# High parts of the later pairs' projection weights: ScalarE instead of GpSimd

## The chip, the cores and the metric

The kernel runs on the 8 NeuronCores of one Trainium2 chip; every core runs the same program on its own share. The metric is the device time of one execution, in microseconds (us), which is that of the slowest core; lower is better. The engines are TensorE (PE), VectorE (DVE), ScalarE (ACT), GpSimd (POOL) and SyncE (SP), which here issues the transfers.

## What is computed

A transformer block with modulated layer norms: attention with 16 causal heads over 4 sequences of 1024 tokens and 1024 features, then a linear layer with routed low rank updates. The part at hand is the attention's projections and products:

```python
h = _layernorm(x, axis=-1) * (1 + ca) + sa
q = split_heads(x @ Wq.T)
k = split_heads(x @ Wk.T)
v = split_heads(x @ Wv.T)
scores = jnp.einsum('bhqd,bhkd->bhqk', q, k)
scores = jnp.where(causal, scores, -jnp.inf)
attn = jax.nn.softmax(scores / jnp.sqrt(jnp.float32(D)), axis=-1)
ctx = jnp.einsum('bhqk,bhkd->bhqd', attn, v)
return ctx @ Wo.T + bo
```

The modulation vectors `sa`, `ca`, `ga`, ... are products of `silu(c)` with a 1024 x 6144 matrix.

## The kernel before

**Work per core.** A core takes half the query tiles of one sequence, for all heads. Heads are treated two at a time, in 8 pairs. The large matmuls take operands of the type float32r (fp32r in the rows); each operand is split into a high and a low part and a product is the sum of three: high by high, low by high, high by low. Splitting a tensor means one copy into the reduced type (the high part) and one subtraction (input minus high, the low part).

**Slots.** Each pair n goes through `SLOTS` = 11 slots. In slot j TensorE computes the scores of unit j (a unit is one head and one query tile, 8 units, 256 to 1024 keys wide), then transposes the probabilities of unit j - 2 into one of two banks `psT` (`transposes`), then in even slots from 4 on makes a context product for two units (`context`), and fills the rest with matmuls of the projections (`project`). A projection half (`unit` 0: queries, 1 and 2: keys, 3 and 4: values) has `ZMM` = 24 matmuls. `PLAN` places them: values of pair n in slots 0 to 2, then queries of pair n + 1 in 3 and 4, keys of pair n + 1 in 5 to 9. Some of the first matmuls of slot 0 stand ahead of the slot's scores: `FIRST_COVER` (20) for pair 0, `LATER_COVER` (18) for the others; what is left of the slot's part follows later in the slot. In the last pair the second value half (unit 4) starts in slot 0 with `FIRST_V` = 16 matmuls and goes on in slot 1 from number 16.

**The chain of a unit.** VectorE takes the row maximum (`negmax`, line 790), ScalarE the exponential into `Pb` (line 657), VectorE inverts the sum and normalises `Pb` in place (line 800: 256, 512, 768, 1024 wide by unit), TensorE transposes, ScalarE copies the high part `PT_hi` (line 669), VectorE subtracts for `PT_lo` (line 808). Values, queries and keys have the same high and low pair of instructions (`Vs` lines 711 and 835, `Qs` and `Ks` lines 703, 826, 829). Each engine works in program order; per slot VectorE's order is: inverse, row maximum, context sum, normalise unit j - 1, low parts of unit j - 2, low parts of values or keys, then in slots 0, 2, 4 and 6 one step of the sum for the late modulation vectors (`late_sum`, lines 849 and 851, from `late_w`).

**The weights.** `W_in` has two buffers of 128x1024, loaded by SP in the order queries, keys, values of each pair (`load_w`). `W_hi` and `W_lo` have one place for each of the three parts. For every part `split_w` on GpSimd waits for the load and for the last matmul that used the old weights (`z_done`), writes `W_hi` as a product with ones (line 397), and then `W_lo` as a difference (line 402). The first two parts of pair 0 get their high part from ScalarE (line 727). SP loads a buffer again once the low part made from it is there (`w_ready`). Value weights are split after slot 2 of the pair before their use, query weights after slot 4 and key weights after slot 9 of the pair before that.

Of the kernel before, what the change touches and what calls it, by code (L numbers as in the profile page):

```python
# [22 lines left out]
ACT = mybir.ActivationFunctionType  # L23
# [10 lines left out]
PAIRS = H // 2  # L34
# [36 lines left out]
ZUNITS = len(UNIT_OF)  # L71
# [3 lines left out]
LAST_UNIT_OF = (0, 2, 4)  # L75
FIRST_V = 16
FIRST_COVER = 20
LATER_COVER = 18
# [3 lines left out]
assert all(sum(counts) == ZMM for _, counts in PLAN.values())  # L82

LATE_SLOTS = (0, 2, 4, 6)


WO_PLAN = {3: (0, 1), 4: (2, 3), 5: (4, 5), 6: (6,), 7: (7,)}
# [10 lines left out]
AHEAD_WORDS = 6 * KT * P + KT * (E + NAG)  # L98
STEPS_PER_VECTOR = KT // len(LATE_SLOTS)
assert len(LATE) * STEPS_PER_VECTOR == PAIRS  # L100
# [25 lines left out]
def ending(n, slot):  # L126

    for pair, unit, _, end in parts_of(n, slot):
        if end == ZMM:
            return pair, unit  # L130
    return None
# [7 lines left out]
def val(n, per, count):  # L139

    return n * per + count
# [26 lines left out]
def attention_phase(nc, x, c, wearly, wlate, wqkv, wo, w, lb, other_limit, mod_cols, identf, ones, ctxT, Wo, wo_at, ahead,  # L168
# [5 lines left out]
    with ExitStack() as ctx:  # L174
# [12 lines left out]
        W = [sb("W_hi", [P, 3, KT, P], F32R), sb("W_lo", [P, 3, KT, P], F32R)]  # L187
        W_in = sb("W_in", [P, 2, KT, P])
# [45 lines left out]
        def psum(name, shape):  # L234
# [24 lines left out]
        w_in, whi_done, w_ready = [sem("w_in0"), sem("w_in1")], sem("whi_done"), sem("w_ready")  # L259
        z_done, zs_done, qkhi_done, qklo_done, qx_done = (  # L260
            sem("z_done"), sem("zs_done"), sem("qkhi_done"), sem("qklo_done"), sem("qx_done"))
# [11 lines left out]
        def late_slice(n, slot):  # L273

            return n * len(LATE_SLOTS) + LATE_SLOTS.index(slot)

# [23 lines left out]
        def _(sp):  # L300
# [43 lines left out]

            load_late(0, LATE_SLOTS[0])
            load_late(0, LATE_SLOTS[1])
            for n in range(PAIRS):
# [29 lines left out]
        @block.gpsimd  # L377
        def _(pool):

            pool.memset(identf[:, :], 0.0).then_inc(consts_a, 1)  # L380
            pool.memset(ident16[:, :], 0.0).then_inc(consts_a, 1)
            pool.memset(ones[:, :], 1.0).then_inc(consts_a, 1)
            pool.iota(mask_i[:, :], pattern=[[1, 2 * P]], base=0, channel_multiplier=-1).then_inc(consts_ready, 1)
            pool.wait_ge(consts_a, 3)
            pool.affine_select(out=identf[:, :], in_=identf[:, :], compare_op=ALU.not_equal, fill=1.0,
                               base=0, pattern=[[-1, P]], channel_multiplier=1).then_inc(consts_ready, 1)
            pool.affine_select(out=ident16[:, :], in_=ident16[:, :], compare_op=ALU.not_equal, fill=1.0,
                               base=0, pattern=[[-1, P]], channel_multiplier=1).then_inc(consts_ready, 1)

            def split_w(pair, part):  # L390
                n = 3 * pair + part
                pool.wait_ge(w_in[n % 2], 16 * (n // 2 + 1))
                if pair:

                    pool.wait_ge(z_done, val(pair - 1, ZUNITS, LAST_UNIT_OF[part] + 1))
                if pair or part == 2:
                    pool.tensor_tensor(out=W[0][:, part, :, :], in0=W_in[:, n % 2, :, :],  # L397
                                       in1=ones[:, 0:1].rearrange("p (a b) -> p a b", a=1).broadcast_to([P, KT, P]),
                                       op=ALU.mult).then_inc(whi_done, 1)

                pool.wait_ge(whi_done, n + 1)
                pool.tensor_tensor(out=W[1][:, part, :, :], in0=W_in[:, n % 2, :, :],  # L402
                                   in1=W[0][:, part, :, :].bitcast(F32), op=ALU.subtract).then_inc(w_ready, 1)

            for part in range(3):
                split_w(0, part)
            for k in range(KT - 1):

                pool.wait_ge(lnhi_done, k + 1)
                pool.tensor_tensor(out=hT[1][:, k, :], in0=Pb[:, k % 2, :], in1=hT[0][:, k, :].bitcast(F32),  # L410
                                   op=ALU.subtract).then_inc(lnlo_done, 1)
            for pair in range(1, PAIRS):
                for part in range(3):
                    split_w(pair, part)
            for t in range(2):
                split_context_lo(pool, t, clo_done)
            for k in range(KT):
                pool.wait_ge(wo_hi, k + 1)
                pool.tensor_tensor(out=Wo_lo[:, k, :], in0=Wo_in[:, k, :], in1=Wo_hi[:, k, :].bitcast(F32),
                                   op=ALU.subtract).then_inc(wo_lo, 1)  # L420
            pool.wait_ge(wo_lo, KT)

        @block.tensor
        def _(pe):
# [190 lines left out]
            for n in range(PAIRS):  # L615
                for j in range(SLOTS):
                    parts = parts_of(n, j)
                    if j == 0:

                        pair, unit, lo, hi = parts[0]  # L620
                        covered = LATER_COVER if n else FIRST_COVER
                        project(pair, unit, lo, covered)
                        parts = [(pair, unit, covered, hi)] if covered < hi else []
                    if j < UNITS:
                        scores(n, j)
                    if j == 1:
                        v_transposes(n, 0)
                    if 2 <= j < UNITS + 2:
                        transposes(n, j - 2)
                    if j == 3:  # L630
                        v_transposes(n, 1)
                    if n == PAIRS - 1 and j == SLOTS - 2:
                        late_columns(len(LATE) - 1)
                    if j >= 4 and j % 2 == 0:
                        context(n, (j - 4) // 2)
                    if j == 0 and n and n % STEPS_PER_VECTOR == 0:
                        late_columns(n // STEPS_PER_VECTOR - 1)
                    for part in parts:
                        project(*part)
                    if n == PAIRS - 1:  # L640
                        for part in OUT_PLAN.get(j, ()):
                            output_projection(*part)
# [6 lines left out]
        def _(act):  # L649
# [30 lines left out]
            def copy_z(pair, unit):  # L680
                act.wait_ge(z_done, val(pair, ZUNITS, unit + 1))

                if unit == 0:
                    if pair:
                        act.wait_ge(vt_done, val(pair, 2, 0))
                elif pair == 0 and unit == V0:
                    act.wait_ge(mask_ready, 2)
                elif unit <= QK:
                    act.wait_ge(qklo_done, val(pair, 2 * QK, 2 * unit))
                else:  # L690
                    act.wait_ge(vt_done, val(pair, 2, 1))
                act.activation(Zs[:, :], psZ[:, :] if pair else first_bank[unit], ACT.Copy  # L692
                               ).then_inc(zs_done, 1)
# [20 lines left out]
            def context_hi(i):  # L714
# [5 lines left out]
                act.wait_ge(ctx_done, val(PAIRS - 1, GROUPS, 0 if i < 2 else GROUPS - 1))  # L720
                act.activation(c_hi[:, tiles, pairs, :], ctxT[:, tiles, pairs, :], ACT.Copy).then_inc(chi_done, 1)

            act.wait_ge(c_loaded, 16)
            act.activation(c_exp[:, :], c_in[:, :], ACT.Exp, scale=-1.0).then_inc(c_exp_done, 1)
            def first_w_hi(part):
# [21 lines left out]
            for unit in range(QK):  # L747
                qk_hi(0, unit)
            copy_z(0, V0)

            for n in range(PAIRS):
                for j in range(SLOTS):
                    if j in GROUP_SLOTS[:-1]:
                        context_lo(n, GROUP_SLOTS.index(j))
                    if 2 <= j < UNITS + 2:
                        pt_hi(n, j - 2)
                    if j < UNITS:
                        exps(n, j)
                    if j in (1, 3):
                        v_hi(n, j // 2)  # L760
                    if j == GROUP_SLOTS[-1]:
                        context_lo(n, GROUPS - 1)
                    ended = ending(n, j - 1) if j else None
                    if ended and ended[1] < QK:
                        qk_hi(*ended)
                    if n == 0 and j == 1:
                        copy_z(0, V0 + 1)
                    elif ending(n, j) and not (n == 0 and j == 0):
                        copy_z(*ending(n, j))
                    if n == PAIRS - 1:  # L770
                        for k in WO_PLAN.get(j, ()):
                            act.wait_ge(wo_in[k // 2], 16)
                            act.activation(Wo_hi[:, k, :], Wo_in[:, k, :], ACT.Copy).then_inc(wo_hi, 1)
                        if j in CONTEXT_SLOTS:
                            context_hi(CONTEXT_SLOTS.index(j))
# [799 lines left out]
```

## Time and profile before

| | |
|---|---|
| time, median of 3 runs | 593.97 us (593.46 to 595.03) |
| the profiled execution | 594.86 us, span of its slowest core (0) 593.1 us |
| spans of cores 0 to 7 | 593.1, 584.6, 592.2, 584.3, 590.5, 583.1, 581.8, 592.3 us |
| busy share of the span, core 0 | PE 87%, DVE 71%, ACT 41%, POOL 29% |
| 22 weight copies of line 397 | 42.0 us of GpSimd, 1910 ns each |
| 24 low parts of line 402 | 57.4 us of GpSimd, 2395 ns each |

The span runs from the first to the last instruction of a core. Busy time of an engine that others don't wait for costs nothing; the pairs run from about 90 us to 478 us, and what counts there is which engine is waited for. The rows that carry the argument stand in a section of their own below.

### The profile page before, as it was taken

To read this page: it belongs to the slowest core of one execution; us is meant where nothing else is said; L and a number is where in the kernel's file an instruction comes from. 1 tells how busy PE (TensorE), PEld (TensorE's weight loads), DVE (VectorE), ACT (ScalarE), POOL (GpSimd) and SP (SyncE) were. 2 spreads that over 40 slices of the span, in tenths; PEclk is the share of its full clock that TensorE was granted. 3 is DMA by queue.
4 is the path that set the end of the run, shared out by engine and by line. 5 is a ranking of instruction groups with operands and counts; after the bars stand their busy time and mean duration, and the time that the engine had idled before them with its cause. 6 is when DMAs were issued, how large, how long until landed. Compare 5 with 4: busy or idle time off the path is not lost. (4 is left out here: it accounts for less than half of the span.)

```text
span 593.1 us, 7436 instructions; the slowest of 8 cores (581.8 to 593.1 us)
## 1 busy us (share of the span) xinstructions
PE 517.4 (87%) x2723; PEld 431.1 (73%) x2723; DVE 420.8 (71%) x762; ACT 243.0 (41%) x460; POOL 169.5 (29%) x84
## 2 busy tenths in 40 slices
PE   0357796999999999999999999999966969699995
PEld 0246684887888788788887787888755846499995
DVE  4899855866874885785776777585378269968864
ACT  1155362554553553463444445445276144132220
POOL 1343445212502412322222222200059154200220
PEclk9968898999999999999999999999977998799998
DMA  7957216242142242241241142212099050110001
GB/s 228 323 192 233 51 22 192 76 138 72 72 141 72 72 142 72 72 142 43 85 120 74 54 121 76 70 36 72 5 248 350 21 217 16 35 35 2 37 36 71
DMA packets 15141, 61.35 MB, mean 103 GB/s; under 512 B 2176, under 2 KB 2560, under 8 KB 13056
## 3 DMA queue, kind: packets, MB, share of 16 engines
q1 hardware_dynamic: 15104, 60.87, 32.2%
q8 instruction: 22, 0.36, 0.3%
q14 instruction: 15, 0.12, 0.1%
HBM read 54.57 MB, written 2.10 MB: 96 GB/s over the span
## 5 line engine op out<-in xcount | busy, mean ns | idle before, releaser
L504 PE MATMUL psX<-hT_hi,W_hi 128*128 128x512 f32 x280 | 114.9, 410 | 0.7 <-ACT Zs L692 0.7
L504 PE MATMUL psX<-hT_lo,W_hi 128*128 128x512 f32 x281 | 110.8, 394 | 0.0
L504 PE MATMUL psX<-hT_hi,W_lo 128*128 128x512 f32 x281 | 110.8, 394 | 0.0
L397 POOL TENSOR_TENSOR W_hi<-W_in,ones 128x1024 fp32r<-128x1024 f32 x22 | 42.0, 1910 | 218.7 <-PE psX L504 205.3
L669 ACT ACTIVATE PT_hi<-psT 128x512 fp32r<-128x512 f32 (+1 forms) x96 | 47.0, 525 | 64.9 <-PE psT L469 64.5
L469 PE MATMUL psT<-identf,Pb 128*128 128x128 f32 x320 | 51.1, 288 | 15.0 <-DVE Pb L800 10.5
L402 POOL TENSOR_TENSOR W_lo<-W_in,W_hi 128x1024 fp32r<-128x1024 f32 x24 | 57.4, 2395 | 22.3 <-ACT W_hi L727 20.6
L808 DVE TENSOR_TENSOR PT_lo<-psT,PT_hi 128x512 fp32r<-128x512 f32 (+1 forms) x96 | 54.2, 591 | 11.0 <-ACT PT_hi L669 10.9
L504 PEld LDWEIGHTS psX<-hT_hi,W_lo 128*128 128x128 f32 x281 | 53.1, 189 | 11.3
L504 PEld LDWEIGHTS psX<-hT_hi,W_hi 128*128 128x128 f32 x280 | 53.2, 190 | 9.9 <-ACT Zs L692 1.1
L504 PEld LDWEIGHTS psX<-hT_lo,W_hi 128*128 128x128 f32 x281 | 53.4, 190 | 8.9
L790 DVE TENSOR_REDUCE negmax<-psB 128x1 f32<-128x512 f32 (+1 forms) x32 | 30.5, 954 | 35.4 <-PE psB L454 35.4
L469 PEld LDWEIGHTS psT<-identf,Pb 128*128 128x128 f32 x320 | 37.0, 146 | 25.4 <-DVE Pb L800 18.0
L800 DVE TENSOR_SCALAR Pb<-Pb,rinv 128x256 f32<-128x256 f32 (+1 forms) x64 | 53.1, 830 | 0.3
L488 PE MATMUL psPV<-PT_hi,Vs 128*128 128x256 f32 x192 | 49.2, 291 | 1.8 <-DVE Vs L835 1.8
L489 PE MATMUL psPV<-PT_lo,Vs 128*128 128x256 f32 x192 | 46.8, 289 | 0.0
L692 ACT ACTIVATE Zs<-psX 128x512 f32<-128x512 f32 x35 | 20.9, 598 | 62.2 <-PE psX L504 62.2
L488 PEld LDWEIGHTS psPV<-PT_hi,Vs 128*128 128x128 f32 x192 | 38.4, 200 | 4.9 <-issue 3.5
L851 DVE SCALAR_TENSOR_TENSOR mod_acc<-late_w,c_silu,mod_acc 128x1024 f32<-128x1024 f32 x28 | 39.3, 1402 | 2.8 <-DMA late_w<-in_wlate 2.6
L790 DVE TENSOR_REDUCE negmax<-psA 128x1 f32<-128x256 f32 (+1 forms) x32 | 21.7, 679 | 24.2 <-PE psA L454 24.2
L657 ACT ACTIVATE Pb<-psA,negmax 128x256 f32<-128x256 f32 (+1 forms) x32 | 22.1, 690 | 40.9 <-DVE negmax L790 40.9
L489 PEld LDWEIGHTS psPV<-PT_lo,Vs 128*128 128x128 f32 x192 | 38.6, 201 | 0.0
(256 smaller groups left out, 1063.3 us busy)
## 6 DMA issues: line engine op xcount, KB each, us to landing
late_w<-in_wlate SPq DMA_DIRECT2D x32, 512.0 KB, 5.3
W_in<-in_wqkv SPq DMA_DIRECT2D x24, 512.0 KB, 5.7
early_w<-in_wearly SPq DMA_DIRECT2D x8, 1024.0 KB, 6.7
Ww_in<-in_w SPq DMA_DIRECT2D x4, 1160.0 KB, 16.5
xn<-in_x SPq DMA_DIRECT2D x8, 512.0 KB, 10.3
Qx<-Qs SPq DMA_DIRECT2D x16, 256.0 KB, 3.7
Wo_in<-in_wo SPq DMA_DIRECT2D x4, 1024.0 KB, 15.0
xt<-in_x SPq DMA_DIRECT2D x4, 512.0 KB, 11.9
```

Of the source, the lines that this page charges most:

```text
L397: pool.tensor_tensor(out=W[0][:, part, :, :], in0=W_in[:, n % 2, :, :], in1=ones[:, 0:1].rearrange("p (a b) -> p a b", a=1).broadcast_to([ ...
L402: pool.tensor_tensor(out=W[1][:, part, :, :], in0=W_in[:, n % 2, :, :], in1=W[0][:, part, :, :].bitcast(F32), op=ALU.subtract).then_inc(w_ ...
L469: last = pe.transpose(psT[i % 2][:, t * P:(t + 1) * P], Pb[:, u % 2, (k0 + t) * P:(k0 + t + 1) * P], identf[:, :])
L488: pe.matmul(psPV[:, q], v, hi[:, k, q], start=k == 0, stop=False)
L489: last = pe.matmul(psPV[:, q], v, lo[:, k, q], start=False, stop=k == tiles - 1)
L504: last = pe.matmul(out, weight, moving, start=i == 0, stop=i == ZMM - 1)
L657: act.activation(Pb[:, u % 2, 0:width], psS[u % 2][:, 0:width], ACT.Exp, bias=negmax[:, u:u + 1], accum_out=rowsum[:, u:u + 1]).then_inc(e ...
L669: act.activation(hi[:, k0:k0 + nk, q:q + P], psT[i % 2][:, 0:nk * P].rearrange("p (k q) -> p k q", q=P), ACT.Copy).then_inc(pthi_done, 1)
L790: dve.tensor_reduce(negmax[:, u:u + 1], psS[u % 2][:, 0:key_tiles(u) * P], AX.X, ALU.max, negate=True).then_inc(max_done, 1)
L800: dve.tensor_scalar(Pb[:, u % 2, 0:width], Pb[:, u % 2, 0:width], rinv[:, u:u + 1], None, ALU.mult).then_inc(norm_done, 1)
L808: dve.tensor_tensor(lo[:, k0:k0 + nk, q:q + P], psT[i % 2][:, 0:nk * P].rearrange("p (k q) -> p k q", q=P), hi[:, k0:k0 + nk, q:q + P].bit ...
L851: ins = dve.scalar_tensor_tensor(out=acc[:, :], in0=late_w[:, i % 2, :], scalar=c_silu[:, k:k + 1], in1=acc[:, :], op0=ALU.mult, op1=ALU.add)
```

## The change

ScalarE makes the high part of every part of the weights of pairs 1 to 7 (`later_w_hi`). For pair 1's queries and keys this stands ahead of the loop over pairs. The other copies stand at the end of three slots, by `HI_SLOTS`: in slot 3 the values of pair n + 1, in slot 5 the queries and in slot 10 the keys of pair n + 2. The copy waits for the load and for `z_done`, as `split_w` did. GpSimd's `split_w` keeps its wait for the load, makes the high part only for the third part of pair 0, and otherwise waits for ScalarE's copy and subtracts. The bound `covered` of the first projection part in slot 0 is now at most the part's own end.

```diff
+HI_SLOTS = {3: (1, 2), 5: (2, 0), 10: (2, 1)}
...
             def split_w(pair, part):
                 n = 3 * pair + part
                 pool.wait_ge(w_in[n % 2], 16 * (n // 2 + 1))
-                if pair:
-
-                    pool.wait_ge(z_done, val(pair - 1, ZUNITS, LAST_UNIT_OF[part] + 1))
-                if pair or part == 2:
+                if part == 2 and pair == 0:
...
-                        covered = LATER_COVER if n else FIRST_COVER
+                        covered = min(hi, LATER_COVER) if n else FIRST_COVER
...
+            def later_w_hi(pair, part):
+                n = 3 * pair + part
+                act.wait_ge(w_in[n % 2], 16 * (n // 2 + 1))
+
+                act.wait_ge(z_done, val(pair - 1, ZUNITS, LAST_UNIT_OF[part] + 1))
+                act.activation(W[0][:, part, :, :], W_in[:, n % 2, :, :], ACT.Copy).then_inc(whi_done, 1)
+
...
             copy_z(0, V0)
+            for part in range(2):
+                later_w_hi(1, part)
...
                         copy_z(*ending(n, j))
+                    if j in HI_SLOTS and n + HI_SLOTS[j][0] < PAIRS:
+                        later_w_hi(n + HI_SLOTS[j][0], HI_SLOTS[j][1])
```

ScalarE before, from the exponential of slot 3 of a middle pair to the exponential of slot 5; in brackets the semaphores that an instruction waits on:

```order
L657 ACTIVATE Pb,rowsum<-psB,negmax 128x1024 [waits tp_done,max_done]
L711 ACTIVATE Vs<-psPV 128x8x64 [waits pv_done,vt_done]
L669 ACTIVATE PT_hi_85<-psT 128x4x128 [waits pv_done,tp_done]
L669 ACTIVATE PT_hi_85<-psT 128x2x128 [waits pv_done,tp_done]
L657 ACTIVATE Pb,rowsum<-psA,negmax 128x256 [waits tp_done,max_done]
L692 ACTIVATE Zs<-psX 128x512 [waits vt_done,z_done]
L678 ACTIVATE ctx_lo<-psPV 64x256 [waits ctx_done,pv_done]
L669 ACTIVATE PT_hi_85<-psT 128x4x128 [waits pv_done,tp_done] x2
```

ScalarE with the change, the same place:

```order
L657 ACTIVATE Pb,rowsum<-psB,negmax 128x1024 [waits tp_done,max_done]
L711 ACTIVATE Vs<-psPV 128x8x64 [waits pv_done,vt_done]
L728 ACTIVATE W_hi<-W_in 128x1024 [waits z_done,w_in1]
L669 ACTIVATE PT_hi_85<-psT 128x4x128 [waits pv_done,tp_done]
L669 ACTIVATE PT_hi_85<-psT 128x2x128 [waits pv_done,tp_done]
L657 ACTIVATE Pb,rowsum<-psA,negmax 128x256 [waits tp_done,max_done]
L692 ACTIVATE Zs<-psX 128x512 [waits vt_done,z_done]
L678 ACTIVATE ctx_lo<-psPV 64x256 [waits ctx_done,pv_done]
L669 ACTIVATE PT_hi_85<-psT 128x4x128 [waits pv_done,tp_done] x2
```

Behind the high part of the values of slot 3 and ahead of the transposed probabilities of slot 4 stands a copy of weights, whose line 728 is that of the changed kernel.

GpSimd before, from the first low part of pair 0's weights to those of pair 1's queries (`hT` is the normalised input):

```order
L402 TENSOR_TENSOR W_lo<-W_in,W_hi 128x1024 [waits whi_done,w_in0]
L402 TENSOR_TENSOR W_lo<-W_in,W_hi 128x1024 [waits whi_done,w_in1]
L397 TENSOR_TENSOR W_hi<-W_in,ones 128x1024 [waits w_in0]
L402 TENSOR_TENSOR W_lo<-W_in,W_hi 128x1024 [waits whi_done]
L410 TENSOR_TENSOR hT_lo<-Pb,hT_hi 128x1024 [waits lnhi_done] x7
L397 TENSOR_TENSOR W_hi<-W_in,ones 128x1024 [waits z_done,w_in1]
L402 TENSOR_TENSOR W_lo<-W_in,W_hi 128x1024 [waits whi_done]
```

GpSimd with the change:

```order
L402 TENSOR_TENSOR W_lo<-W_in,W_hi 128x1024 [waits whi_done,w_in0]
L402 TENSOR_TENSOR W_lo<-W_in,W_hi 128x1024 [waits whi_done,w_in1]
L397 TENSOR_TENSOR W_hi<-W_in,ones 128x1024 [waits w_in0]
L402 TENSOR_TENSOR W_lo<-W_in,W_hi 128x1024 [waits whi_done]
L410 TENSOR_TENSOR hT_lo<-Pb,hT_hi 128x1024 [waits lnhi_done] x7
L402 TENSOR_TENSOR W_lo<-W_in,W_hi 128x1024 [waits whi_done,w_in1]
L402 TENSOR_TENSOR W_lo<-W_in,W_hi 128x1024 [waits whi_done,w_in0]
```

The products with ones are gone from the row; the low parts follow each other, each behind the semaphore of ScalarE's copy.

TensorE in slot 0 of the last pair, as a difference, between the matmuls of the second value half and the scores of unit 0:

```order
 L504 MATMUL psX<-hT_hi,W_lo 128x512
 L504 MATMUL psX<-hT_hi,W_hi 128x512
-L504 MATMUL psX<-hT_lo,W_hi 128x512
-L504 MATMUL psX<-hT_hi,W_lo 128x512
 L451 MATMUL psA<-Ks_81,Qs_79 128x256
 L452 MATMUL psA<-Ks_81,Qx_80 128x256
```

Two matmuls, those with the numbers 16 and 17, stood there and stand again in slot 1; with the change they stand in slot 1 alone.

## Rows read from the trace of the kernel before

**Rows 1.** the page, part 1: busy time, share of the span, instructions of each engine.

```profile
PE 517.4 (87%) x2723; PEld 431.1 (73%) x2723; DVE 420.8 (71%) x762; ACT 243.0 (41%) x460; POOL 169.5 (29%) x84
```

**Rows 2.** busy time by stretches: the last slots of pair 0's time and pair 2's time.

```profile
99.30:145.60 46.30, 45.05 (x239) 37.15 (x239) 34.52 (x55) 21.47 (x45) 11.94 (x6) 0.94 0.30 96
...
191.50:237.40 45.90, 45.31 (x250) 37.08 (x249) 33.71 (x52) 21.88 (x45) 12.87 (x6) 1.00 0.30 92
```

**Rows 3.** TensorE in time, slot 4 of pair 2: start, length, instruction, idle before.

```profile
199.43 0.28 PE L451 MATMUL psA<-Ks,Qs 128*128 128x256 f32 x1
...
199.94 1.03 PE L469 MATMUL psT<-identf,Pb 128*128 128x128 f32 x6
201.23 0.35 PE L488 MATMUL psPV<-PT_hi,Vs 128*128 128x256 f32 x1 [0.25 <-DVE Vs L835]
...
202.17 0.45 PE L504 MATMUL psX<-hT_hi,W_hi 128*128 128x512 f32 x1
```

**Rows 4.** VectorE in time, pair 2: slots 4, 8 and 10.

```profile
197.16 2.73 DVE L800 TENSOR_SCALAR Pb<-Pb,rinv 128x768 f32<-128x768 f32 x1
...
201.40 0.74 DVE L800 TENSOR_SCALAR Pb<-Pb,rinv 128x1024 f32<-128x1024 f32 x1
202.06 1.01 DVE L808 TENSOR_TENSOR PT_lo<-psT,PT_hi 128x512 fp32r<-128x512 f32 x2
...
217.52 0.60 DVE L800 TENSOR_SCALAR Pb<-Pb,rinv 128x768 f32<-128x768 f32 x1
...
228.05 2.84 DVE L829 TENSOR_TENSOR Ks<-Zs,Ks 64x512 fp32r<-64x512 f32 x2 [0.24 <-ACT Ks L703]
```

**Rows 5.** GpSimd in time, pair 2: low parts of value and of key weights.

```profile
197.07 2.39 POOL L402 TENSOR_TENSOR W_lo<-W_in,W_hi 128x1024 fp32r<-128x1024 f32 x1
...
227.23 2.40 POOL L402 TENSOR_TENSOR W_lo<-W_in,W_hi 128x1024 fp32r<-128x1024 f32 x1
```

**Rows 6.** ScalarE in time: slots 3, 4 and 6 of pair 2, slot 0 of pair 3.

```profile
198.38 0.59 ACT L711 ACTIVATE Vs<-psPV 128x512 fp32r<-128x512 f32 x1
200.63 0.88 ACT L669 ACTIVATE PT_hi<-psT 128x512 fp32r<-128x512 f32 x2 [1.67 <-PE psT L469]
...
210.38 0.39 ACT L669 ACTIVATE PT_hi<-psT 128x256 fp32r<-128x256 f32 x1 [1.27 <-PE psT L469]
...
232.07 0.47 ACT L657 ACTIVATE Pb<-psA,negmax 128x256 f32<-128x256 f32 x1 [3.40 <-DVE negmax L790]
```

**Rows 7.** ScalarE's copy of weights, all instructions of line 727: min/median/max ns.

```profile
L727 ACT ACTIVATE W_hi<-W_in x2: 1056/1056/1057, 21.4 to 22.5; 128x1024 fp32r<-128x1024 f32 x2
```

**Rows 8.** TensorE in time, end of pair 2: projection, then first scores of pair 3.

```profile
230.49 0.39 PE L504 MATMUL psX<-hT_lo,W_hi 128*128 128x512 f32 x1
230.71 0.39 PE L504 MATMUL psX<-hT_hi,W_lo 128*128 128x512 f32 x1
230.95 0.39 PE L451 MATMUL psA<-Ks,Qs 128*128 128x256 f32 x1
```

**Rows 9.** TensorE in time, pair 0, slots 2 and 4.

```profile
97.23 0.44 PE L469 MATMUL psT<-identf,Pb 128*128 128x128 f32 x2 [3.17 <-DVE Pb L800]
...
106.35 0.28 PE L451 MATMUL psA<-Ks,Qs 128*128 128x256 f32 x1
...
108.55 0.44 PE L504 MATMUL psX<-hT_hi,W_hi 128*128 128x512 f32 x1
```

**Rows 10.** VectorE in time, pair 0: core 0, and last row core 1.

```profile
95.50 0.76 DVE L849 TENSOR_SCALAR mod_acc<-late_w,c_silu 128x1024 f32<-128x1024 f32 x1 [3.74 <-DMA late_w<-in_wlate]
...
100.77 3.04 DVE L851 SCALAR_TENSOR_TENSOR mod_acc<-late_w,c_silu,mod_acc 128x1024 f32<-128x1024 f32 x1
...
92.75 0.75 DVE L849 TENSOR_SCALAR mod_acc<-late_w,c_silu 128x1024 f32<-128x1024 f32 x1 [2.02 <-DMA late_w<-in_wlate]
```

**Rows 11.** GpSimd's last low part of the weights: core 0, then core 1.

```profile
384.27 2.39 POOL L402 TENSOR_TENSOR W_lo<-W_in,W_hi 128x1024 fp32r<-128x1024 f32 x1
...
381.28 2.39 POOL L402 TENSOR_TENSOR W_lo<-W_in,W_hi 128x1024 fp32r<-128x1024 f32 x1
```


## What the change does to the time: the prediction

> **What bounds the kernel now.** I read the page's busy shares first, then stretches, then TensorE, VectorE, GpSimd and ScalarE in order of time. TensorE has the largest share of the span, ScalarE and GpSimd much room [rows 1]. In the attention pairs it is plainly the bound: busy 45.31 of 45.90 us at full clock [rows 2]. So an edit there is worth only the idle time of TensorE that it removes, and what VectorE or GpSimd save in busy time is worth nothing by itself.
>
> Where does TensorE idle? In slot 4 of pair 2 the short scores start at 199.43 and the next projection at 202.17, 2.74 us, with a wait for the last value low part ahead of the context product at 201.23 [rows 3]. Behind this stands VectorE: normalising 128x768 probabilities took 2.73 us at 197.16, and 0.60 four slots later [rows 4]. Under the long one lies GpSimd's low part of the value weights, 197.07 to 199.46 [rows 5]; VectorE's instruction ended 0.43 after it. So the two do not run together: the one that starts second waits. The same 2.72 to 2.73 stands in pairs 1 to 6, not in pair 0. Two other places show it off TensorE's path: two key low parts take 2.84 us at 228.05 beside GpSimd's work from 227.23 [rows 4, 5], yet the scores that need them start 0.24 after the projection matmul ahead of them, the normal distance being 0.22 [rows 8].
>
> **The change, part by part.** *Gone:* 21 GpSimd copies, each some 1.9 us of GpSimd time. Nobody waited for them: for value weights the copy is made in slot 3 and used eight slots later.
>
> *Added:* 21 ScalarE copies. The same instruction in the same shape took 1.056 us [rows 7]. In slot 3 it comes behind the value copy that ends at 198.97, so it runs to about 200.05; ScalarE's next work started at 200.63 after 1.67 idle [rows 6] and, with TensorE not held, may want to start near 200.35: hidden. In slot 5 ScalarE had 1.27 idle before 210.38, in slot 10 and after 3.40 idle before 232.07 [rows 6]: hidden, with up to 0.3 us of delay to a high part in slot 6 that TensorE needs only in slot 8. Cost taken: nothing; if the cover is gone, it is the second rival's. The input and the freeing of the old weights that the copy waits for are several us old in each slot. SP loads the buffer again after the low part, which comes some 2 to 3 us later than now; these loads have tens of us.
>
> *Moved:* GpSimd's low part. For value weights it starts when ScalarE's copy ends, about 200.05, and no longer at 197.07. The 768 wide normalisation then runs freely, 197.16 to 197.76, 2.1 us earlier; the value low part follows ScalarE's value copy, to about 199.7, well before TensorE's context product. TensorE then needs 0.35 for three score matmuls, 0.59 for six transposes (0.10 each) and the 0.94 from 201.23 to 202.17 [rows 3]: 1.88, against 2.74. That is 0.86 saved. A lower bound is pair 0, where the normalisation is not held but VectorE is late for another reason: 106.35 to 108.55 is 2.20 [rows 9], so 0.54 saved. I take 0.8, near the free course, since the reason of pair 0 does not exist later. Six pairs (1 to 6): **4.8 us** (3.2 to 5.2).
>
> *What is late next:* the low part now lies on 200.05 to 202.45, and the 1024 wide normalisation, 0.74 long at 201.40 [rows 4], would be ready at about 200.4. It is held to about 203.2. The two low parts behind it (1.01) end near 204.2. TensorE wants both in slot 5, which it reaches at about 204.7 (205.54 in the old trace less 0.8). Slack 0.5 to 1.5 us; cost nothing. Between the waiting normalisation and the next row maximum stand these low parts and one sum with the modulation weights, so the row maximum of slot 5 comes perhaps 0.6 late; its probabilities are transposed two slots on. In slots 5 and 10 the shift takes GpSimd off the query and key low parts; TensorE did not wait for them: nothing.
>
> The Trainium skill, "SBUF — State Buffer", section on its two separate sides, says that GpSimd and VectorE take a shared port pair as an exclusive lock held for the whole instruction, and the loser fully blocks. That speaks against this edit as much as for it, since GpSimd keeps its two-input work: whatever VectorE does at 200 is held as long as what it did at 197. By the rule alone the long normalisation would be 2.4 us late at its new place; the row of 2.73 against 0.60 agrees with it.
>
> *Pair 0.* On core 0 the first sum with the modulation weights waits 3.74 us for its transfer, to 95.50 (core 1: 92.75) [rows 10], and TensorE idles 3.17 [rows 9]. The load of the next value weights is issued once the first low part is done. This is now 3 us later, so the modulation weights share the queues with less. They should land before 94; but GpSimd's second low part then lies on 92.1 to 94.5 and holds the sum: it ends near 95.25 and not 96.26, 1.0 us gained. Further on the sum of 3.04 us at 100.77, of a kind that takes 1.27 free, and a normalisation are no longer held: 0.25 for the transposes of slot 3, 0.25 in slot 4. Sum **1.5 us**. From below 0.25, if the transfer lands as before; from above 2.5: core 1, whose weights land in time, is 3.0 us ahead at the last low part [rows 11], 1.1 of it from before, so 1.9, and 0.5 for the holds.
>
> *Last pair.* The bound of the first projection part goes from 18 to 16 where the table says 16. The old kernel did products 16 and 17 twice; two matmuls go, at a distance of 0.22 to 0.24 [rows 8]: **0.45 us**, all on TensorE's path, with the loads of the output weights behind it.
>
> The sum is 4.8 + 1.5 + 0.45 = 6.75 us. The profiled execution took 594.86 (span 593.1 and 1.8 around it): 588.1 then. The median of the runs is 0.89 below that execution, so the forecast is 593.97 - 6.75 = **587.2**.
>
> **The rivals.** *The stall only moves.* The held 1024 wide normalisation makes TensorE wait in slot 5 for what it gained in slot 4. It needs the low part to end 1.5 us later than 202.45, or the low parts of slot 4 to be wanted earlier. For it: the hold is certain, and 0.5 us is the smallest slack. Against: the work it holds is wanted a slot later than what is held now. Then 0.45 and up to 0.3 remain: 593.3.
>
> *ScalarE becomes the wait (slower).* Its copies in slots 3 and 5 stand ahead of high parts of probabilities. Its spare of 1.67 and 1.27 us shrinks by what TensorE gains. If both copies reach TensorE in full, they cost 2 x 1.056 x 6 = 12.7 against 6.75: 600. It decides from where the spare falls below 1.06 and TensorE waits for the transposed bank. For it: slot 5 has 0.2 us left at best. Against: two banks alternate, and the context product follows two slots later.
>
> *Only the lower bounds hold:* 0.54 x 6 + 0.25 + 0.45 = 3.9: 590.0.
>
> *More comes in pair 0 and at the end.* Cores 0, 2, 4 and 7 span 590.5 to 593.1, the others 581.8 to 584.6. They landed late in pair 0 and have a granted clock of 0.94 there [rows 2]. If they lose neither, pair 0 gives 2.5, and their later loads come less far behind their neighbour's; with 5.2 in the pairs and 1 to 2 us at the end some 10 us: 584.
>
> **How the numbers follow.** The forecast 0.58, the lower bounds 0.14, more 0.15; these are faster by over 0.3% (below 592.2, about what a measurement can tell from no change): 0.87. The stall that only moves 0.08: the same. ScalarE as the wait 0.05: slower. The range takes in the lower bounds with 1 us to spare and the larger gain with 0.5: 583.5 to 591.0; out of it lie the last two and a tail of the larger gain, under 0.2.
>
> **What would show it.** In the changed trace the 768 wide normalisation takes 0.6 in pairs 1 to 6 and the 1024 wide one in slot 4 up to 2.8; TensorE goes from the slot's scores to the next projection in about 1.9; no wait stands ahead of slot 5's transposes; ScalarE's copies take 1.06 each; a pair is 0.8 us shorter; the first modulation sum on core 0 ends before 95.5. The prediction is wrong if TensorE's waits in slots 5 to 10 grow by more than 0.3 us a pair, or if the cores that are last now gain less than those that are first.

## The result, and the profile after

| | before | changed |
|---|---|---|
| median of the runs | 594.66 us (8 runs) | 586.29 us (7 runs) |
| profiled execution: span of the slowest core | 593.1 us | 585.8 us |
| spans of cores 0 to 7 | 593.1, 584.6, 592.2, 584.3, 590.5, 583.1, 581.8, 592.3 | 585.8, 575.9, 575.2, 581.2, 577.7, 584.1, 582.5, 582.7 |
| ratio to before | | 0.9872 [0.9855, 0.9889] |

The ratio is 7.6 us of 594.66. The forecast was 6.75 us and 587.2 us. The medians lie 8.4 us apart; the ratio, here and below, is taken without the executions in a slower state that some fall into whatever the kernel (608.37 us among the eight before), while the medians, in the table below too, can count them.

Busy shares and instructions of the changed kernel, core 0, to be held against [rows 1]:

```profile
PE 513.3 (88%) x2721; PEld 431.7 (74%) x2721; DVE 413.9 (71%) x762; ACT 263.8 (45%) x481; POOL 129.1 (22%) x63
```

TensorE is busy 4.1 us less, ScalarE 20.8 us more (21 instructions), GpSimd 40.4 us less. VectorE is busy 6.9 us less though it does the same work: that is, on balance, less time in which it was held.

TensorE in order of time, slot 4 of pair 2 (start, length, instruction), where [rows 3] went from 199.43 to 202.17:

```profile
197.11 0.28 PE L451 MATMUL psA<-Ks,Qs 128*128 128x256 f32 x1
...
197.46 0.82 PE L469 MATMUL psT<-identf,Pb 128*128 128x128 f32 x6
198.04 0.36 PE L488 MATMUL psPV<-PT_hi,Vs 128*128 128x256 f32 x1
...
198.99 0.45 PE L504 MATMUL psX<-hT_hi,W_hi 128*128 128x512 f32 x1
```

1.88 us from the scores to the next projection, 2.74 before, and no wait is left. VectorE there, against [rows 4]:

```profile
194.84 0.61 DVE L811 TENSOR_SCALAR Pb<-Pb,rinv 128x768 f32<-128x768 f32 x1
...
196.69 0.69 DVE L846 TENSOR_TENSOR Vs<-psPV,Vs 128x512 fp32r<-128x512 f32 x1 [0.64 <-ACT Vs L711]
...
198.00 2.67 DVE L811 TENSOR_SCALAR Pb<-Pb,rinv 128x1024 f32<-128x1024 f32 x1
200.59 1.01 DVE L819 TENSOR_TENSOR PT_lo<-psT,PT_hi 128x512 fp32r<-128x512 f32 x2
...
207.85 1.97 DVE L811 TENSOR_SCALAR Pb<-Pb,rinv 128x512 f32<-128x512 f32 x1
...
224.87 1.40 DVE L840 TENSOR_TENSOR Ks<-Zs,Ks 64x512 fp32r<-64x512 f32 x2 [0.24 <-ACT Ks L703]
228.32 0.42 DVE L801 TENSOR_REDUCE negmax<-psA 128x1 f32<-128x256 f32 x1 [2.05 <-PE psA L454]
```

The 768 wide normalisation takes 0.61 and not 2.73. The 1024 wide one behind it takes 2.67 and not 0.74, the 512 wide one of slot 6 1.97 and not 0.48, which was before:

```profile
211.87 0.48 DVE L800 TENSOR_SCALAR Pb<-Pb,rinv 128x512 f32<-128x512 f32 x1
```

The two key low parts take 1.40, not 2.84. (The 768 wide normalisations are called those of slots 4 and 8, where TensorE transposes their result; VectorE does them one slot earlier. The 1024 and 512 wide ones are named by VectorE's own slots, 4 and 6; their results are transposed in slots 5 and 7.) GpSimd and ScalarE:

```profile
197.74 2.38 POOL L402 TENSOR_TENSOR W_lo<-W_in,W_hi 128x1024 fp32r<-128x1024 f32 x1 [15.37 <-ACT W_hi L728]
207.15 2.40 POOL L402 TENSOR_TENSOR W_lo<-W_in,W_hi 128x1024 fp32r<-128x1024 f32 x1 [7.03 <-ACT W_hi L728]
226.72 2.39 POOL L402 TENSOR_TENSOR W_lo<-W_in,W_hi 128x1024 fp32r<-128x1024 f32 x1 [17.17 <-ACT W_hi L728]
```

```profile
196.54 1.06 ACT L728 ACTIVATE W_hi<-W_in 128x1024 fp32r<-128x1024 f32 x1
198.10 0.87 ACT L669 ACTIVATE PT_hi<-psT 128x512 fp32r<-128x512 f32 x2 [0.50 <-PE psT L469]
...
205.95 1.06 ACT L728 ACTIVATE W_hi<-W_in 128x1024 fp32r<-128x1024 f32 x1
207.20 0.39 ACT L669 ACTIVATE PT_hi<-psT 128x256 fp32r<-128x256 f32 x1 [0.19 <-PE psT L469]
...
225.51 1.06 ACT L728 ACTIVATE W_hi<-W_in 128x1024 fp32r<-128x1024 f32 x1
228.78 0.48 ACT L657 ACTIVATE Pb<-psA,negmax 128x256 f32<-128x256 f32 x1 [2.20 <-DVE negmax L801]
```

The value low part starts 0.14 after ScalarE's copy ends and now lies under the 1024 wide normalisation; the query low part (207.15) lies under the 512 wide one. ScalarE still waits 0.50, 0.19 and 2.20 us after its three copies: they are covered, in slot 6 narrowly. At the end of the pair TensorE passes from the projection to the first scores:

```profile
227.53 0.39 PE L504 MATMUL psX<-hT_hi,W_lo 128*128 128x512 f32 x1
227.76 0.28 PE L451 MATMUL psA<-Ks,Qs 128*128 128x256 f32 x1
227.87 0.28 PE L452 MATMUL psA<-Ks,Qx 128*128 128x256 f32 x1
```

The second score matmul starts 0.11 after the first; in [rows 8] the first stood at 230.95, and the second started 0.22 later:

```profile
231.17 0.28 PE L452 MATMUL psA<-Ks,Qx 128*128 128x256 f32 x1
```

The length of a pair can be read to 0.02 us from one instruction that comes once in each. It is the 768 wide normalisation of slot 4, in pair 1 and in pair 6, first before, then changed, both on core 0:

```profile
149.46 2.73 DVE L800 TENSOR_SCALAR Pb<-Pb,rinv 128x768 f32<-128x768 f32 x1
...
384.36 2.73 DVE L800 TENSOR_SCALAR Pb<-Pb,rinv 128x768 f32<-128x768 f32 x1
```

```profile
148.13 0.61 DVE L811 TENSOR_SCALAR Pb<-Pb,rinv 128x768 f32<-128x768 f32 x1
...
378.12 0.61 DVE L811 TENSOR_SCALAR Pb<-Pb,rinv 128x768 f32<-128x768 f32 x1
```

234.90 us for five pairs, 229.99 with the change. All eight cores agree within 0.1 us in either kernel, whatever their span. This stretch, and two within it, are the measure of what follows, since run times scatter by 1 to 2 us:

| kernel | time and ratio to before | pairs 1 to 6 | slot 4 to 8 | slot 8 to 4, pairs 1, 3, 5 | the same, pairs 2, 4 | pair 6 to 7 | ahead of pair 1 |
|---|---|---|---|---|---|---|---|
| before | 594.66 | 234.90 | 20.37 | 27.33 | 25.55 | 49.14 | 56.7 |
| changed | 586.29, 0.9872 | 229.99 | 19.50 | 27.21 | 25.43 | 47.83 | 55.3 |
| e1 | 594.13, 0.9991 | 234.90 | 20.38 | 27.33 | 25.55 | 48.70 | 57.1 |
| e2 | 587.10, 0.9859 | 230.59 | 19.50 | 27.33 | 25.53 | 47.82 | 55.4 |
| e3 | 591.91, 0.9975 | 233.48 | 20.37 (pair 4: 19.50) | 27.21 | 25.44 | 48.69 | 57.3 |
| e4 | 586.43, 0.9868 | 230.58 | 19.50 | 27.33 | 25.54 | 47.83 | 55.4 |
| e5 | 590.33, 0.9929 | 232.35 | 19.97 | 27.21 | 25.44 | 48.31 | 56.0 |
| e6 | 585.90, 0.9862 | 229.98 | 19.50 | 27.21 | 25.43 | 47.83 | 55.9 |
| e7 | 587.15, 0.9875 | 229.98 | 19.50 | 27.21 | 25.43 | 47.83 | 56.4 |
| e8 | 587.04, 0.9881 | 230.74 | 19.50 | 26.88 | 26.32 | 47.84 | 56.4 |
| e10 | 584.89, 0.9867 | 228.98 | 19.50 | 26.88 | 25.44 | 47.83 | 55.3 |
| e11 | 586.25, 0.9882 | 229.99 | 19.50 | 27.21 | 25.43 | 47.83 | 55.8 |

All in us. "Slot 4 to 8" goes from the 768 wide normalisation of slot 4 to that of slot 8 of a pair, "slot 8 to 4" on to the next pair, named by the pair it begins in; the sum over five pairs is the third column. "Ahead of pair 1" goes from the first row maximum to slot 4 of pair 1 and is a mean over eight cores of one execution, which differ among themselves by up to 4 us; the other columns hold for all cores within 0.2. In e8 it also holds the longer slot 0 of pair 1. e9 has another cover in each pair, so its pairs are told apart in the text.

Much of the spread in the last column is TensorE's granted clock, which differs from core to core in pair 0. From 90 to 110 us, cores 0 and 1, first before, then changed; the last numbers but two are the mean granted clock:

```profile
90.00:110.00 20.00, 15.10 (x70) 11.80 (x71) 13.21 (x22) 7.20 (x17) 7.32 (x4) 0.83 0.56 184
90.00:110.00 20.00, 15.39 (x87) 11.97 (x86) 14.57 (x25) 8.58 (x20) 7.63 (x4) 1.00 0.53 169
```

```profile
90.00:110.00 20.00, 15.96 (x75) 12.94 (x76) 12.61 (x23) 8.83 (x19) 6.97 (x3) 0.83 0.49 151
90.00:110.00 20.00, 16.52 (x92) 13.18 (x91) 15.65 (x29) 11.46 (x26) 5.64 (x3) 1.00 0.47 161
```

A mean of 0.83 is 1.2 GHz, the lower of the two levels, for about a third of the stretch. Before, the stretch ahead of pair 1 took 57.7 us on the four cores with 0.83 and 56.1 on the two with 1.00; with the change it took 56.5 on the three with 0.83 and 54.6 on the two with 1.00. Like against like the change gains 1.2 and 1.6 us there. What decides which core gets the low clock is not shown: ahead of their first transposes, TensorE had idled 1.75 us on core 1 of the changed kernel (1.00) and 1.72 on core 4 (0.83).

### The profile page after: what moved, and what is told of

It reads as the page before. It is cut to its first block and busy times, and to the rows that moved or that the text cites. A ratio compares the mean times of both kernels' runs of the same rounds, so it can differ in the third digit from the quotient of the medians.

```text
span 585.8 us, 7453 instructions; the slowest of 8 cores (575.2 to 585.8 us)
## 1 busy us (share of the span) xinstructions
PE 513.3 (88%) x2721; PEld 431.7 (74%) x2721; DVE 413.9 (71%) x762; ACT 263.8 (45%) x481; POOL 129.1 (22%) x63
## 5 line engine op out<-in xcount | busy, mean ns | idle before, releaser
L402 POOL TENSOR_TENSOR W_lo<-W_in,W_hi 128x1024 fp32r<-128x1024 f32 x24 | 57.1, 2381 | 275.5 <-ACT W_hi L728 254.1
L469 PE MATMUL psT<-identf,Pb 128*128 128x128 f32 x320 | 49.7, 286 | 13.7 <-DVE Pb L811 9.1
L811 DVE TENSOR_SCALAR Pb<-Pb,rinv 128x256 f32<-128x256 f32 (+1 forms) x64 | 59.5, 930 | 0.3
L692 ACT ACTIVATE Zs<-psX 128x512 f32<-128x512 f32 x35 | 20.9, 598 | 63.7 <-PE psX L504 63.7
L657 ACT ACTIVATE Pb<-psB,negmax 128x512 f32<-128x512 f32 (+1 forms) x32 | 28.9, 904 | 15.3 <-DVE negmax L801 15.3
```

The lines of the kernel that those rows point to most:

```text
L469: last = pe.transpose(psT[i % 2][:, t * P:(t + 1) * P], Pb[:, u % 2, (k0 + t) * P:(k0 + t + 1) * P], identf[:, :])
L657: act.activation(Pb[:, u % 2, 0:width], psS[u % 2][:, 0:width], ACT.Exp, bias=negmax[:, u:u + 1], accum_out=rowsum[:, u:u + 1]).then_inc(e ...
L811: dve.tensor_scalar(Pb[:, u % 2, 0:width], Pb[:, u % 2, 0:width], rinv[:, u:u + 1], None, ALU.mult).then_inc(norm_done, 1)
```

## The experiments

Theory A: the gain is where the value low part lies in time; whatever GpSimd and ScalarE do besides is of no weight. Theory B: the gain is GpSimd work taken away, copy by copy.

**e1, the covered line alone.**

```diff
-                        covered = LATER_COVER if n else FIRST_COVER
+                        covered = min(hi, LATER_COVER) if n else FIRST_COVER
```

> The kernel before with the one line on the covered matmuls of slot 0, so without the two doubled matmuls of the last pair; all weight copies stay on GpSimd. Both theories: 0.45 us less than before, 594.2 against 594.7; normalising 128x768 in slot 4 stays at 2.73 us in pairs 1 to 6; from that instruction of pair 6 to that of pair 7 it takes 0.45 us less than the 49.14 of before.

594.13 us, ratio 0.9991 [0.9968, 1.0014]. By time alone nothing can be told. By the trace the stretch from pair 6 to pair 7 falls from 49.14 to 48.70 and nothing else in the pairs moves: 0.44 us for the two matmuls.

**e2, ScalarE copies value weights only.**

```diff
-HI_SLOTS = {3: (1, 2), 5: (2, 0), 10: (2, 1)}
+HI_SLOTS = {3: (1, 2)}
...
+    return (pair, part) == (0, 2) or (pair > 0 and part < 2)
...
-                if part == 2 and pair == 0:
+                if on_pool(pair, part):
+                    if pair:
+                        pool.wait_ge(z_done, val(pair - 1, ZUNITS, LAST_UNIT_OF[part] + 1))
...
-            for part in range(2):
-                later_w_hi(1, part)
```

The line with `return` is that of `on_pool`, which says what copies GpSimd makes; they count on a semaphore of their own.

> The changed kernel with only the value weights copied by ScalarE (slot 3); the copies of query and key weights go back to GpSimd, right after their matmuls, with a semaphore of their own. Theory A (the gain is the later start of the value low part, which no longer holds the normalisation of slot 4): 0.86 in each of six pairs, 0.45 for the doubled matmuls and about 0.5 in pair 0, some 588.5; the normalisation takes 0.6. Theory B (the gain is GpSimd time taken away, each copy alike): a third of it, some 591.8.

587.10 us, ratio 0.9859 [0.9814, 0.9904], as the changed kernel within the interval. Slot 4 to 8 has the whole 0.87; slot 8 to 4 stays at 27.33. Five pairs take 4.3 us less than before, of the 4.9 us of the changed kernel. Seven copies of 21 bring nearly all: B falls.

**e3, ScalarE copies query and key weights only.**

```diff
-HI_SLOTS = {3: (1, 2), 5: (2, 0), 10: (2, 1)}
+HI_SLOTS = {5: (2, 0), 10: (2, 1)}
...
+    return part == 2
...
-                if part == 2 and pair == 0:
+                if on_pool(pair, part):
+                    if pair:
+                        pool.wait_ge(z_done, val(pair - 1, ZUNITS, LAST_UNIT_OF[part] + 1))
```

> The complement: query and key weights copied by ScalarE (ahead of the loop, slots 5 and 10), the value weights copied by GpSimd right after slot 2 as before. Theory A: the normalisation of slot 4 is held for 2.1 us again; what remains is 0.45, 0.11 a pair at the first scores of a pair and some 1 us in pair 0, about 592.5. Theory B: two thirds of the gain, about 589.4.

591.91 us, ratio 0.9975 [0.994, 1.001]. 14 of the 21 copies bring 0.11 a pair, at the first scores, as theory A has it, and the 0.44. One pair makes an exception that tells more than the rule, on all eight cores: in pair 4 the normalisation of slot 4 took 0.61. VectorE and GpSimd on core 0, first pair 2, then pair 4:

```profile
194.88 2.40 POOL L416 TENSOR_TENSOR W_lo<-W_in,W_hi 128x1024 fp32r<-128x1024 f32 x1
...
288.61 2.61 POOL L416 TENSOR_TENSOR W_lo<-W_in,W_hi 128x1024 fp32r<-128x1024 f32 x1
```

```profile
194.97 2.73 DVE L825 TENSOR_SCALAR Pb<-Pb,rinv 128x768 f32<-128x768 f32 x1
...
288.35 0.61 DVE L825 TENSOR_SCALAR Pb<-Pb,rinv 128x768 f32<-128x768 f32 x1
```

In pair 2 GpSimd's subtraction starts 0.09 ahead and VectorE pays 2.1 us. In pair 4 VectorE starts 0.26 ahead; then GpSimd's 2.40 becomes 2.61 and VectorE pays nothing. That pair's stretch from slot 4 to 8 is 19.50, as in the changed kernel. Why GpSimd's copy stands 0.3 us later in this pair stays open.

**e4, no later copies on ScalarE at all; GpSimd only waits longer with the value weights.** This is the kernel before, with the line of e1 and two lines more.

```diff
                     pool.wait_ge(z_done, val(pair - 1, ZUNITS, LAST_UNIT_OF[part] + 1))
+                    if part == 2:
+                        pool.wait_ge(vhi_done, val(pair - 1, 2, 2))
```

> The kernel before, with the covered line, in which ScalarE copies no later weights; GpSimd only waits with the value weights until ScalarE has made the value high part of slot 3, and then copies and subtracts as before. Theory A: most of the gain without ScalarE: 0.86 a pair, 0.45 for the matmuls, about 589; the 768 wide normalisation takes 0.6, the 1024 wide one up to 2 us more than its 0.74. Theory B: nothing but the 0.45, 594.2.

586.43 us, ratio 0.9868 [0.9825, 0.9911]; slot 4 to 8 is 19.50. GpSimd and VectorE in slot 4 of pair 2, core 0:

```profile
195.21 1.90 POOL L399 TENSOR_TENSOR W_hi<-W_in,ones 128x1024 fp32r<-128x1024 f32 x1 [17.21 <-ACT Vs L713]
197.18 2.74 POOL L404 TENSOR_TENSOR W_lo<-W_in,W_hi 128x1024 fp32r<-128x1024 f32 x1
```

```profile
193.23 0.61 DVE L802 TENSOR_SCALAR Pb<-Pb,rinv 128x768 f32<-128x768 f32 x1
...
196.40 1.26 DVE L802 TENSOR_SCALAR Pb<-Pb,rinv 128x1024 f32<-128x1024 f32 x1
```

The same gain without moving any work to another engine. What is missing against the changed kernel is 0.12 a pair, the key weights' part. The time lies 2.6 us below the expected 589: the expectation had left out pair 0, where this kernel gains as the changed one does (55.4 ahead of pair 1).

**e5, ScalarE's value copy one slot earlier.**

```diff
-HI_SLOTS = {3: (1, 2), 5: (2, 0), 10: (2, 1)}
+HI_SLOTS = {2: (1, 2), 5: (2, 0), 10: (2, 1)}
```

> The changed kernel with ScalarE's copy of the value weights at the end of slot 2, not 3; every engine does the same work. Theory A (where the value low part lies decides): it then starts some 2.4 us earlier, again under the 768 wide normalisation of slot 4, which takes about 2.4 us; TensorE's wait of slot 4 comes back for the larger part, 0.4 to 0.6 a pair, about 589.5. Theory B (GpSimd's work taken away decides): as the changed kernel, 586.3.

590.33 us, ratio 0.9929 [0.9907, 0.9951]. Every engine has the changed kernel's work, and more than half of the loss of slot 4 is back, as theory A has it: 0.47 of 0.87 us a pair. VectorE and GpSimd, core 0:

```profile
192.88 2.33 DVE L811 TENSOR_SCALAR Pb<-Pb,rinv 128x768 f32<-128x768 f32 x1
```

```profile
192.40 2.40 POOL L402 TENSOR_TENSOR W_lo<-W_in,W_hi 128x1024 fp32r<-128x1024 f32 x1 [11.98 <-ACT W_hi L728]
```

**e6, pair 1's query and key weights on GpSimd again.**

```diff
-                if part == 2 and pair == 0:
+                if on_pool(pair, part):
...
+    return (pair, part) in ((0, 2), (1, 0), (1, 1))
...
-            for part in range(2):
-                later_w_hi(1, part)
```

> The changed kernel, but the query and key weights of pair 1 are copied by GpSimd, as before, and not by ScalarE ahead of the loop. If the later load of the next value weights is what brings the first modulation weights earlier on the cores that waited most: about 1 us of the gain of pair 0 goes on those cores, 587.3. If not: 586.3, the stretch from the first row maximum to slot 4 of pair 1 unchanged.

585.90 us, ratio 0.9862 [0.9808, 0.9916]. The first modulation sum starts 2.9 us after the first row maximum (mean of the cores), 2.1 in the changed kernel and 2.7 before: the transfer does land later. The stretch ahead of pair 1 is 55.9 against 55.3, but five cores have the clock of 0.83 here and three in the changed kernel. On cores with that clock it is 56.9 against 56.5, on cores with 1.00 it is 54.0 against 54.6. So no more than 0.4 us hangs on the later load, where the prediction had 1.0. The time of landing itself has some weight: among the five cores of this run with 0.83, the one whose sum starts soonest, at 2.4 us, takes 56.3, the others, at 3.3 to 3.8, take 56.5 to 57.4.

**e7, every ScalarE copy twice.**

```diff
+                act.activation(W[0][:, part, :, :], W_in[:, n % 2, :, :], ACT.Copy).then_inc(extra, 1)
+                act.wait_ge(extra, n - 2)
                 act.activation(W[0][:, part, :, :], W_in[:, n % 2, :, :], ACT.Copy).then_inc(whi_done, 1)
```

> The changed kernel with each of the 21 copies on ScalarE made twice, 2.1 us instead of 1.06; the second lies behind the first. ScalarE then reaches the high parts of slots 4 and 6 some 0.5 and 0.9 us late. If TensorE has slack there as forecast: 586.5. If ScalarE becomes the wait: 1.4 us a pair, about 594.5.

587.15 us, ratio 0.9875 [0.9824, 0.9925], and 229.98 us over five pairs. ScalarE on core 0:

```profile
197.73 1.06 ACT L731 ACTIVATE W_hi<-W_in 128x1024 fp32r<-128x1024 f32 x1
198.70 0.85 ACT L670 ACTIVATE PT_hi<-psT 128x512 fp32r<-128x512 f32 x2
...
207.15 1.06 ACT L731 ACTIVATE W_hi<-W_in 128x1024 fp32r<-128x1024 f32 x1
208.11 0.37 ACT L670 ACTIVATE PT_hi<-psT 128x256 fp32r<-128x256 f32 x1
```

It goes from the second copy to the high part with no idle time left; against the start of slot 4 the high parts come some 0.5 and 0.8 us later, and a pair is no longer for it. So ScalarE had 1.06 us more to spare in each of the three slots. GpSimd's low parts start later too, and hold neither the 1024 wide normalisation (0.75) nor the 512 wide one (0.48).

**e8, 24 covered matmuls.** The wait of TensorE ahead of the first value transposes of a pair was left; could it be covered?

```diff
-LATER_COVER = 18
+LATER_COVER = 24
```

> The changed kernel with all 24 matmuls of the first value half ahead of the first scores of a pair (18 before): the key low parts are now ready 1.4 us earlier relative to TensorE or not, the scores come later. If the wait of 0.27 us ahead of the first value transposes can be covered so: 0.25 in each of seven pairs, about 584.6. If the scores' chain was what needed the cover at 18: TensorE waits in slot 2, above 587.

587.04 us, ratio 0.9881 [0.984, 0.9923]. Both answers at once: ahead of pairs 2, 4 and 6, which begin with the column sums of the modulation, 0.34 us is gained; ahead of pairs 3 and 5 0.89 is lost.

**e9, a number for each pair.**

```diff
-LATER_COVER = 18
+COVERS = {1: 19, 2: 24, 3: 21, 4: 22, 5: 15, 6: 20, 7: 18}
```

> The changed kernel with another number of covered matmuls in slot 0 of each pair: pairs 1 to 6 have 19, 24, 21, 22, 15 and 20 instead of 18 (the last pair keeps its 16). Read from the trace, from the 768 wide normalisation of slot 8 of a pair to that of slot 4 of the next: with 24 ahead of every pair's scores this was 26.87 against 27.22 for pairs 2, 4 and 6 (which begin with the column sums of the modulation) and 26.32 against 25.43 for pairs 3 and 5. If the cover ends the wait for the copy of the first value half: pair 2 as there, pairs 4 and 6 in between; pair 3 with 21 between 25.43 and 26.32. If the chain of scores wants them early: pair 5 with 15 no longer than 25.43.

585.35 us, one run beside 593.22. The stretch is 26.88 into pair 2 (24) and 27.20 into pairs 4 (22) and 6 (20): only all 24 gain, and the expectation that these two would lie in between is missed. Into pair 3 (21) it is 25.63, into pair 5 (15) 25.44.

**e10, 24 for the pairs that gain.**

```diff
-                        covered = min(hi, LATER_COVER) if n else FIRST_COVER
+                        covered = min(hi, LATER_COVER if n % 2 else 24) if n else FIRST_COVER
```

> The changed kernel with 24 covered matmuls in pairs 2, 4 and 6 and 18 in the others: 0.34 us in each of three pairs, 1.0 us, some 585.3; the stretches from slot 8 to slot 4 of the next pair are 26.88 for these three pairs and 25.43 for the others.

584.89 us, ratio 0.9867 [0.984, 0.9893]; five pairs take 228.98 us. By the trace this is 1.0 us faster than the changed kernel on every core. By run time the two cannot be told apart, and they were not timed against each other.

**e11, the value low part after both normalisations.**

```diff
                 pool.wait_ge(whi_done, n + 1)
+                if pair and part == 2:
+                    pool.wait_ge(norm_done, val(pair - 1, UNITS, 4))
```

> The changed kernel with one wait more on GpSimd: its value low part also waits until VectorE has normalised the 1024 wide unit of slot 4, so that neither normalisation is held. If the hold of the 1024 wide one costs TensorE nothing, as forecast: nothing changes, 229.98 us over five pairs, 586.3. If it costs: up to 0.11 a pair less.

586.25 us, ratio 0.9882 [0.9854, 0.9911], 229.99 us over five pairs: to 0.02 us the changed kernel. The hold of up to 2 us on the 1024 wide normalisation costs nothing.

## Why the prediction was right, and where it was not

**The value low part, 4.8 forecast.** Right in its mechanism: e4 and e5 only shift the split of the value weights in time, e4 on GpSimd alone, and gain or lose with where the low part comes to lie. The size was low: slot 4 gives 0.87 in each of six pairs, 5.2 us, and the prediction had worked out 0.86 and then took 0.8 for caution toward pair 0. The free course was the right bound.

**The key weights, forecast at nothing.** This step failed. It read from two starts 0.24 apart that the scores did not wait. The delay shows one place later: the second score matmul started 0.22 after the first where 0.11 is free. Without GpSimd beside the key low parts this goes, 0.11 to 0.12 a pair in each of the five stretches from slot 8 to slot 4 between pairs 1 and 6 (e2 lacks it, e3 has it), 0.6 us.

**Pair 0, 1.5 forecast.** The size holds: 1.2 us on cores with a granted clock of 0.83, 1.6 with 1.00. Over the runs the stretch ahead of pair 1 is 57.0 in the three kernels whose value weights GpSimd splits right after slot 2 (before, e1, e3) and 55.3 to 56.4, mean 55.7, in the changed kernel, e2, e4 to e7, e10 and e11, 1.3 us less. But the size is luck, for the main cause was wrong, and this is the step that failed most plainly: 1.0 of the 1.5 was put down to the later load of weights, which lets the modulation weights land sooner. On core 0 it went as told: the first sum ends at 95.13, with 95.25 forecast. Over the cores it does not. They start this sum 0.6 us sooner on the mean, but it is then held, 0.75 becoming 0.79 to 1.58, and it ends only 0.2 us sooner after the first row maximum. The runs agree: where the load is later (changed, e3, e5, e8 to e11) the sum ends 3.5 us after the first row maximum on the mean, and where it is not (before, e1, e2, e4, e6) also 3.5. e3, which has the later load, takes 57.3 with all eight cores at 0.83, where such cores of the kernel before take 57.7, so it gains 0.4; e2, e4 and e6, which lack the later load, take 56.5 to 56.9 on cores with 0.80 to 0.83, near the 56.5 of the changed kernel. What decides is the split of pair 1's value weights: it held the second modulation sum, 3.04 us in [rows 10], until GpSimd was done with this low part on core 0:

```profile
100.31 2.42 POOL L402 TENSOR_TENSOR W_lo<-W_in,W_hi 128x1024 fp32r<-128x1024 f32 x1
```

That sum took 3.03 to 3.08 us on seven cores before, and 1.27 or 1.28 on all eight with the change:

```profile
94.28 0.85 DVE L860 TENSOR_SCALAR mod_acc<-late_w,c_silu 128x1024 f32<-128x1024 f32 x1 [2.04 <-DMA late_w<-in_wlate]
...
99.39 1.27 DVE L862 SCALAR_TENSOR_TENSOR mod_acc<-late_w,c_silu,mod_acc 128x1024 f32<-128x1024 f32 x1
...
101.78 0.61 DVE L811 TENSOR_SCALAR Pb<-Pb,rinv 128x768 f32<-128x768 f32 x1
...
106.36 1.25 DVE L811 TENSOR_SCALAR Pb<-Pb,rinv 128x1024 f32<-128x1024 f32 x1
```

The prediction had counted only 0.5 us for this and the normalisation beside it. On the mean of the cores slot 4 of pair 0 is reached 2.1 us sooner. The next four slots then take 0.8 us more, since the low clock now falls partly behind this point: they take 20.9 to 21.1 us on cores with 0.83 and 19.0 on those with 1.00.

**The doubled matmuls, 0.45 forecast:** 0.44 (e1).

The parts measured are 5.2 + 0.6 + 1.3 + 0.44 = 7.5 us, against 7.6 by the ratio. From slot 4 of pair 7 to the end of the span no systematic change is seen: it takes 152.3 to 159.6 us before and 153.5 to 159.9 with the change, by core.

**What is late next** was forecast as free for the 1024 wide normalisation, with a slack of 0.5 to 1.5 us, and is (e11). That the 512 wide one of slot 6 would be held too, 1.97 us, was not said; it costs nothing either, as in e7 it is not held (0.48) and a pair takes the same time.

**The rivals.** The wait of TensorE did not move to slot 5; only the hold of VectorE did. ScalarE did not become the wait, and could not have by its copies alone: it has more room than the 0.2 us seen in slot 6 (e7), since the high part made there is wanted two slots later. Only the lower bounds, and a larger gain at the end through the cores that are late: neither. Which cores end late differs from run to run, in kernels with equal pairs, so the sign that the last cores should gain no less than the first cannot be read.

**The rule of the exclusive lock** (the Trainium skill, "SBUF — State Buffer", section on its two separate sides) was weighed as speaking against the change, since the hold would only move. Both halves held: the hold moved in nearly full length, 2.67 in place of 2.73, and e3's pair 4 shows that the one that starts first wins. It cost nothing at its new place because TensorE wants that result one slot later.

## What to carry to other kernels

When two engines hold each other up, look first at when their instructions start, not at how much either does: here 21 copies given to another engine did little more than two lines of waiting do (e4), and seven of them one slot earlier gave back more than half of what slot 4 had gained (e5). A stall that moves is worth its move if its new victim is wanted later, and the order of start decides, down to a tenth of a microsecond. And a steady loop is measured far better by the distance of one recurring instruction in the trace than by run times: 0.1 us a pair was plain here, 1 us in the run time was not. Ahead of the steady part the granted clock comes first: a core with half clock for a few us there was 1.6 to 2.0 us behind one without, more than the change was worth at that place.

## What was not expected of the hardware

The hold works alike both ways, and is long or short by what is left of the instruction that started first. When VectorE came second, it ended 0.41 to 0.43 us after GpSimd's subtraction, though its 768 wide normalisation needs 0.61 alone (2.73 before, 2.33 in e5, started 0.09 and 0.48 behind); the 1024 wide one of 0.74 ended 0.55 after it with the change. So the last fifth of a microsecond ran beside GpSimd's. When VectorE started first, it had 0.35 us left in e3 and 0.47 in e4, and GpSimd's 2.40 became 2.61 and 2.74, longer by that less 0.13 or 0.14. The cheap order here is VectorE first only because its instruction is the short one.
